# A state-space scan kernel: the products of a row of y on four quarters of the PE array, and another order of all queues

**Trace summary.** The page is one execution under the profiler, slowest core; times in us unless marked ns, Lnnn a source line. Parts: engine busy times, 40 slices in busy tenths (PEclk is TensorE's granted clock), DMA queues, the critical chain, the costliest instruction groups (busy, mean ns, idle before and its releaser), DMA issues.

```text
span 4464.3 us, 107346 instructions
## 1 busy us (share of the span) xinstructions
PE 4133.3 (93%) x40782; PEld 3523.2 (79%) x40782; DVE 3974.8 (89%) x7184; ACT 3057.8 (68%) x4483; POOL 3876.8 (87%) x2758
## 2 busy tenths in 40 slices
PE   0289999999999999999999999999999999999997
PEld 0268888888888888888888888888888888888886
DVE  8789999999999999999999999999999999999992
ACT  0067777777777777777776777777777777777774
POOL 0179999999999999999999999999999999999986
PEclk9889999999999999999999999999999999999998
DMA  9301111111111111111111111111111111111101
GB/s 389 124 17 39 40 32 39 40 36 37 40 38 35 39 40 31 39 40 40 34 40 39 33 39 40 32 39 40 40 34 40 39 33 39 40 32 40 41 25 33
DMA packets 114762, 212.76 MB, mean 48 GB/s; under 512 B 19664, under 2 KB 86096, under 8 KB 111184
## 3 DMA queue, kind: packets, MB, share of 16 engines
q1 hardware_dynamic: 114256, 205.90, 15.2%
HBM read 155.50 MB, written 50.33 MB: 46 GB/s over the span
## 4 chain that ended last, share of the span: by engine, by line
PE 89%; DVE 7%; issue 2%; DMA 1%; POOL 1%; ACT 0%; SPq 0%; DVEq 0%; POOLq 0%; ACTq 0%
PE conv L1108 21%; PE shared L1152 18%; PE shared L1108 18%; PE ybank L1247 9%; PE shared L1204 5%; PE ybank L1228 5%; PE shared L1194 4%; PE shared L1125 3%; PE shared L1260 2%; PE shared L1214 2%; DVE yboth L777 2%; DVE acc L829 2%; DVE acc L833 1%; PE shared L1181 1%; PE shared L1185 1%
## 5 line engine op out<-in xcount | busy, mean ns | idle before, releaser
L401 POOL TENSOR_TENSOR R<-dAs,cst 128x1024 fp32r<-128x1024 f32 x384 | 788.0, 2052 | 242.3 <-PE shared L1204 201.8
L829 DVE SCALAR_TENSOR_TENSOR acc<-conv,wcv,acc 128x504 f32<-128x504 f32 x1152 | 807.1, 728 | 79.1 <-PE conv L1108 73.7
L833 DVE SCALAR_TENSOR_TENSOR acc<-conv,wcv,acc 128x504 f32<-128x504 f32 x1152 | 801.6, 732 | 4.6
L480 POOL TENSOR_TENSOR yboth<-ya,yboth 128x512 f32<-128x512 f32 x384 | 492.9, 1284 | 69.6 <-ACT ya L556 63.4
L487 POOL TENSOR_TENSOR ylo<-yboth,yhi 128x768 fp32r<-128x768 f32 x256 | 471.9, 1855 | 61.9 <-ACT yhi L565 61.9
L424 POOL TENSOR_TENSOR L<-L,G 128x512 f32<-128x512 f32 x384 | 495.9, 1298 | 15.5 <-ACT L L655 8.7
L1108 PE MATMUL conv<-xhi,win_lo 128*128 128x512 f32 (+1 forms) x1344 | 409.4, 413 | 44.6 <-DVE xlo L979 24.0
L556 ACT ACTIVATE ya<-shared,bet,gam 128x512 f32<-128x512 f32 x384 | 298.0, 776 | 176.4 <-POOL yboth L480 120.0
L1247 PEld LDWEIGHTS ybank<-Xboth,L 64*64 64x64 f32 x12288 | 374.0, 135 | 42.0 <-issue 34.2
L1247 PE MATMUL ybank<-Xboth,L 64*64 64x64 f32 x12288 | 400.4, 220 | 0.0
L565 ACT ACTIVATE yhi<-yboth 128x768 fp32r<-128x768 f32 x256 | 209.7, 843 | 275.3 <-PE shared L1152 216.6
(11 more groups left out here) (133 smaller groups left out, 10734.7 us busy)
## 6 DMA issues: line engine op xcount, KB each, us to landing
xt<-in_x_channels_dram SPq DMA_DIRECT2D x64, 768.0 KB, 4.7
xres<-in_x_dram SPq DMA_DIRECT2D x512, 96.0 KB, 2.5
out_dram<-xres SPq DMA_DIRECT2D x512, 96.0 KB, 2.2
yboth<-in_x_channels_dram SPq DMA_DIRECT2D x8, 2048.0 KB, 9.8
acc<-in_x_channels_dram SPq DMA_DIRECT2D x8, 2048.0 KB, 9.7
Xboth<-in_x_channels_dram SPq DMA_DIRECT2D x8, 2048.0 KB, 9.8
yboth<-in_L_conv_W_in_dram SPq DMA_DIRECT2D x2, 790.0 KB, 9.2
Xboth<-in_W_out_dram SPq DMA_DIRECT2D x1, 1152.0 KB, 9.1
```

Of the source, the lines that this page charges most:

```text
L401: pool.tensor_tensor(R[:, :, :, :].rearrange("p s h l -> p (s h) l"), a, tri.unsqueeze(1).to_broadcast([128, 16, W]), ALU.mult).then_inc(s ...
L480: pool.tensor_tensor(yz[:, m], ya[:, :], yz[:, m], ALU.mult).then_inc(sem["yp"], 1)
L829: return dve.scalar_tensor_tensor(out=a[:, :, 1:W], in0=s3[:, :, 0:W - 1], scalar=weight(ky, 0), in1=a[:, :, 1:W], op0=ALU.mult, op1=ALU.add)
L833: return dve.scalar_tensor_tensor(out=a[:, :, 0:W - 1], in0=s3[:, :, 1:W], scalar=weight(ky, 2), in1=a[:, :, 0:W - 1], op0=ALU.mult, op1=A ...
```

**Timings so far.**

| quantity | value |
|---|---|
| time, median of 3 runs | 4,467.96 us (4,466.85 to 4,468.51) |
| profiled execution: its time / span of its trace | 4,466.11 us / 4,464.3 us |
| TensorE matmul busy | 4,133.3 us, 93% |
| TensorE weight load busy | 3,523.2 us, 79% |
| VectorE busy | 3,974.8 us, 89% |
| GpSimd busy | 3,876.8 us, 87% |
| ScalarE busy | 3,057.8 us, 68% |
| chain of work that ended last, share by engine | PE 89%, DVE 7%, issue 2% |
| granted TensorE clock, mean | 0.99 |

**Task.**

```python
zxbcdt = gn(x) @ W_in                       # 384 -> 768 (z) + 768 (x) + 16 (B) + 16 (C) + 12 (dt)
dt  = softplus(dt + dt_bias)
xBC = silu(conv3x3_depthwise(xBC) + b_conv)
# per image, row (chunk) c and head h (12 heads of 64 channels, 16 states)
Y_diag = einsum('bclhn,bcshn,bhcls,bcshp->bclhp', C, B, L, x * dt)      # within the row
Y_off  = einsum('bclhn,bchpn,bhcl->bclhp', C, states, state_decay_out)  # from the state before it
y = Y_diag + Y_off + x * D
y = layernorm(y) * gamma + beta
out = x + (y * silu(z)) @ W_out
```

**Modification.** It has three parts. In `y_from_state` each matmul of 64 rows by 128 columns of the array becomes two of 64 by 64. In `y_in_row` the column half that a matmul uses is no longer its row half, but for `ybank[1]` the other one, so the four matmuls of a pair and head lie on four different quarters. `ybank[1]` then holds the two images in swapped partition halves, and `take_y` reads it in two additions of 64 partitions each; the semaphore `yv` counts 9 a row instead of 6, and `y_in_row` waits for `yo_mm`. And the calls of every queue, and `FILLS`, stand in another order.

```diff
-                for p in range(PR):
-                    for b in range(2):
-                        rows = slice(64 * b, 64 * b + 64)
-                        last = pe.matmul(ybank[b][:, 128 * p:128 * p + 128], CET[rows, p], Sbd[rows, p].rearrange("p h d -> p (h d)"),
-                                         start=(p == 0), stop=False, skip_group_check=True)
+                for p in range(PR):
+                    for b, i in ((0, 0), (1, 0), (0, 1), (1, 1)):
+                        rows, to = slice(64 * b, 64 * b + 64), 64 * (i ^ b)
+                        last = pe.matmul(ybank[b][to:to + 64, 128 * p:128 * p + 128], CET[rows, p, 64 * i:64 * i + 64],
+                                         Sbd[rows, p].rearrange("p h d -> p (h d)"), start=(p == 0), stop=False, skip_group_check=True)
...
+                wait(pe, "yo_mm", r, g + 1)
...
                         for i, b in ((0, 0), (1, 1), (0, 1), (1, 0)):
                             h = 2 * b + hh
-                            rows = slice(64 * i, 64 * i + 64)
+                            rows, to = slice(64 * i, 64 * i + 64), 64 * (i ^ b)
                             at = 128 * p + 64 * hh
-                            last = pe.matmul(ybank[b][rows, at:at + 64], L[rows, p, h], Xd[rows, slot, p, 64 * h:64 * h + 64],
+                            last = pe.matmul(ybank[b][to:to + 64, at:at + 64], L[rows, p, h], Xd[rows, slot, p, 64 * h:64 * h + 64],
                                              start=False, stop=True, skip_group_check=True)
...
+            def tokens_of(b):
+
+                if b == 0:
+                    return [(slice(0, 128), slice(0, 128))]
+                return [(slice(64 * i, 64 * i + 64), slice(64 - 64 * i, 128 - 64 * i)) for i in range(2)]
...
-                dve.tensor_tensor(y[:, :, at:at + 128], ybank[b][:, :].rearrange("p (a c) -> p a c", a=PR),
-                                  Xtok[:, slot, :, 128 * b:128 * b + 128], ALU.add).then_inc(sem["yv"], 1)
+                for dst, src in tokens_of(b):
+                    dve.tensor_tensor(y[dst, :, at:at + 128], ybank[b][src, :].rearrange("p (a c) -> p a c", a=PR),
+                                      Xtok[dst, slot, :, 128 * b:128 * b + 128], ALU.add).then_inc(sem["yv"], 1)
```

Of the new order, the end of a step of TensorE's queue before, and the start of a step after (the same calls, one row later by name):

```diff
-                y_transposed(r, 0)
-                y_transposed(r, 1)
-                c_channels(t, 0)
-                y_transposed(r, 2)
-                scan_state(r, 2)
-                conv_input(n, 2)
-                y_from_state(t, 0)
-                y_transposed(r, 3)
-                x_tokens(t, 0)
-                x_tokens(t, 1)
-                y_transposed(r, 4)
-                c_channels(t, 1)
...
+                y_transposed(q, 0)
+                conv_input(t, 2)
+                y_transposed(q, 1)
+                x_tokens(r, 0)
+                c_channels(r, 0)
+                y_transposed(q, 2)
+                x_tokens(r, 1)
+                y_transposed(q, 3)
                 conv_input(t, 3)
+                y_transposed(q, 4)
+                y_from_state(r, 0)
+                scan_state(r, 0)
                 y_transposed(q, 5)
+                c_channels(r, 1)
                 x_tokens(r, 2)
                 y_in_row(r, 0, 0)
-                y_in_row(r, 0, 1)
-                scan_state(r, 0)
                 decay_matrix(r, 2)
                 conv_input(t, 4)
+                y_in_row(r, 0, 1)
```

More of the change, by code:

```diff
@@ L107 @@
     sz=6, ya=6, xh=1, dtv=1, du=3, de=1, bc_act=2, xc_act=6, xk=6, L=6, cet=3, sbd=3, yh=4, bg=7,
-    xl=1, tap=42, tapb=14, dch=15, gb=3, yv=6, bst=12, ss=3, agg=4, yn=4, ot=4,
+    xl=1, tap=42, tapb=14, dch=15, gb=3, yv=9, bst=12, ss=3, agg=4, yn=4, ot=4,
     xn=2, R=6, Mv=6, be=3, ce=3, xd=3, xD=3, sd=3, rs=4, yp=6, ylo=4,
@@ L114 @@
 FILLS = [
[9 rows of a table removed]
-    ("cet", 1, 0, "cet", 2),
[10 rows of a table added]
 ]
@@ L349, in _ @@
             for j, k, n, t, r, q, o in steps():
-                load_residual(r, 1)
[L351 to L358, removed]
+                store(q, 0)
+                load_residual(q, 2)
+                load_x(k)
+                store(q, 2)
+                store(q, 1)
+                load_residual(q, 3)
+                store(q, 3)
+                load_residual(r, 0)
+                load_residual(r, 1)
             for s in range(2):
@@ L490, in _ @@
             for j, k, n, t, r, q, o in steps():
+                decay_steps(q, 5)
+                masked(q, 2, 0)
+                x_dt(q, 2)
                 masked(q, 2, 1)
+                x_D(q, 2)
                 decay_steps(r, 0)
-                x_D(q, 2)
+                decay_state(q, 2)
                 scale_BC(q, 2, "be")
+                scale_row(n)
                 decay_steps(r, 1)
-                decay_state(q, 2)
                 for m in range(0, 4):
                     ln_scale(q, m)
-                scale_row(n)
+                decay_steps(r, 2)
+                decay_state(r, 0)
                 masked(r, 0, 0)
-                decay_steps(r, 2)
                 scale_BC(r, 0, "ce")
+                masked(r, 0, 1)
                 gated(q, 0)
-                masked(r, 0, 1)
+                scale_BC(r, 0, "be")
                 gated(q, 1)
-                scale_BC(r, 0, "be")
+                scale_BC(r, 1, "ce")
                 gated(q, 2)
-                scale_BC(r, 1, "ce")
+                x_dt(r, 0)
                 gated(q, 3)
-                x_dt(r, 0)
                 gated(q, 4)
-                decay_state(r, 0)
+                scale_BC(r, 2, "ce")
                 gated(q, 5)
-                scale_BC(r, 2, "ce")
+                x_D(r, 0)
                 gated_low(q, 0)
@@ L517, in _ @@
                 decay_steps(r, 3)
+                masked(r, 1, 0)
                 gated_low(q, 2)
-                x_D(r, 0)
                 gated_low(q, 3)
@@ L522, in _ @@
                 x_dt(r, 1)
-                masked(r, 1, 0)
+                x_D(r, 1)
                 scale_BC(r, 1, "be")
+                decay_state(r, 1)
                 masked(r, 1, 1)
-                x_D(r, 1)
                 decay_steps(r, 4)
[L528 to L531, removed]
         @block.scalar
@@ L631, in take_x @@
                 wait(act, "xk_mm", r, j + 1)
-                wait(act, "yv", r, 2 * g - 2)
+                wait(act, "yv", r, 3 * g - 3)
                 wait(act, "xd", r, g - 1)
@@ L684, in _ @@
             for j, k, n, t, r, q, o in steps():
-                for m in range(0, 3):
+                softplus_exp(t)
+                silu_bc(r)
+                begin_row(t, BC)
+                exp_decay(r, 0)
+                state_blocks(r, 0)
+                decays(r)
+                begin_row(t, 0)
+                for m in range(0, 4):
                     ln_normalise(q, m)
                 exp_decay(r, 1)
-                ln_normalise(q, 3)
-                decays(r)
-                begin_row(t, 0)
                 affine(q, 0)
@@ L693, in _ @@
                 affine(q, 1)
-                take_cet(r, 0)
-                affine(q, 2)
                 begin_row(t, 1)
                 silu_conv(r, 1)
-                affine(q, 3)
+                affine(q, 2)
                 take_x(r, 0)
                 take_x(r, 1)
+                affine(q, 3)
+                take_cet(r, 0)
+                begin_row(t, 2)
                 affine(q, 4)
                 silu_conv(r, 2)
-                begin_row(t, 2)
                 take_cet(r, 1)
                 affine(q, 5)
+                gated_high(q, 0)
+                begin_row(t, 3)
+                gated_high(q, 1)
+                state_blocks(r, 1)
                 take_x(r, 2)
[L707 to L710, removed]
                 exp_decay(r, 2)
                 gated_high(q, 2)
+                silu_conv(r, 3)
+                gated_high(q, 3)
+                silu_conv(r, 4)
+                gate(r, 0)
                 take_x(r, 3)
-                gated_high(q, 3)
-                gate(r, 0)
-                silu_conv(r, 4)
                 gate(r, 1)
+                gate(r, 2)
                 begin_row(t, 4)
                 exp_decay(r, 3)
-                gate(r, 2)
                 gate(r, 3)
+                begin_row(t, 5)
+                gate(r, 4)
                 silu_conv(r, 5)
+                x_hi(n)
+                state_blocks(r, 2)
                 take_x(r, 4)
-                state_blocks(r, 1)
-                gate(r, 4)
-                x_hi(n)
                 gate(r, 5)
-                begin_row(t, 5)
+                exp_decay(r, 4)
                 take_x(r, 5)
-                exp_decay(r, 4)
-                state_blocks(r, 2)
+                exp_decay(r, 5)
                 take_dt(n)
-                exp_decay(r, 5)
                 take_cet(r, 2)
[L735 to L739, removed]
         @block.vector
@@ L954, in y_statistics @@
                     return
-                wait(dve, "yv", r, 2 * g + 2)
```

(136 more changed lines are left out.)

**Forecast.** TensorE was taken to bound the steady stretch, busy 4,062.68 of 4,180 us, its work hardly changing; a third of its 117 us idle time saved gave 4,468 - 38 = 4,430 us, range 4,290 to 4,495.

**After the run.** About level: a run takes 0.24% less time than it did.

The changed kernel takes 4,456.16 us, the median of 10 runs (4,454.34 to 4,463.61); the kernel before takes 4,468.19 us beside it (10 runs, 4,465.84 to 4,469.46). The ratio is 0.9976, with a 95% interval of 0.9966 to 0.9985: 12 us faster, and clear of noise. The profiled execution took 4,456.84 us, its span is 4,455.0 us.

The account below looks back on a forecast made before the run.

Parts of the forecast that it names:

- four quarters would leave TensorE's work as it is: In-row product stays near 2.05 us and state product near 1.06 us, since pace follows weight-load width.
- The rival that the prediction gave one chance in three: In-row product on four quarters overlaps weight loads: about 18 ns an instruction, 172 us less TensorE work; one chance in three.
- VectorE gets 130 us more, off the path: One more addition per group, 192 of 675 ns, lifts VectorE to about 3,908 us in the stretch, still under TensorE.
- the new order takes a third of TensorE's 117 us of idle time: Moved residuals, transposes of y and bank rota cut TensorE's idle time between 220 and 4,400 us, saving 38 us.
- The wait for the residual: TensorE's largest wait, before a transpose of C needing a residual's bank: about 1.7 us a row, 106.8 us in 61 rows.
- with overlapping quarters VectorE's busy time would be the bound, near 4,310 us: If in-row loads overlap, TensorE loses 172 us and VectorE's 3,908 us bounds the stretch; one chance in three.

**Why the prediction was wrong in its steps and its size.**

Forecast was 4,430 us, faster by 38 us, with a range of 4,290 to 4,495 us; measured was 4,456.16 us, faster by 12. The direction and the range hold, the size does not, and the steps behind it do not either.

The main cause of the outcome: with the new order in place the four quarters take 187 us of work from TensorE and are worth 171 us of time (4,626.8 us with the old products in that order, 4,456.2 us with the new ones); but that order by itself costs 159 us (4,626.8 against 4,467.8 us for the old order with the old products). The difference, 12 us, is what was measured. The order can't be left out either: the old order with the new products takes 4,525.7 us.

| products and additions | old order | new order |
|---|---|---|
| two quarters, one addition per bank | 4,467.8 us | 4,626.8 us |
| four quarters, one addition per bank | 4,423.7 us | 4,447.6 us |
| four quarters, split addition (the change) | 4,525.7 us | 4,456.2 us |

The middle line is no kernel to use: with one addition for `ybank[1]` the two images of each pair stay swapped in half of the channels. The 4,423.7 us were taken beside a kernel before of 4,466.8 us. And 33 us or so of the 4,525.7 go with TensorE's clock, which falls to its lower level in every second row of that kernel (rows of 67.1 us with a fall, 66.0 without), 14 times in the one with 4,423.7 us, and hardly in the others.

- *That four quarters would leave TensorE's work as it is, because the pace goes by the width of the weight load.* This step failed. The in-row product fell from 31 to 17 ns an instruction with loads of 64 columns in both kernels, and the two products keep TensorE busy 464.75 us instead of 619.00. After the change the state product has the same 64-wide loads and takes 32 ns with 128 moving columns. So with all four quarters in use the pace follows the moving columns: twice the columns, about twice the time (17 and 32 ns). The evidence was a coincidence: 67 ns for a load of 128 columns with 16 moving ones, and 68 ns for a load of 128 with 128 moving ones on two quarters. The Trainium skill, "TensorEngine Tiling (Array Packing)", section Tiling Modes, says that different tiles can do their weight loads and their matmuls in parallel; the trace agrees, since 64-wide loads follow each other every 17 ns where 32 ns had looked like their price. The rival that the prediction gave one chance in three, that the quarters overlap their loads, had this part right: it said 18 ns and 172 us; it was 17 ns, and 154 us of busy time (183 with the order left alone).
- *That VectorE gets 130 us more, off the path.* The size was 152 us (395.7 less 244.0), near enough. But whether they lie on the path depends on the order: in the old one they cost 102 us (4,423.7 to 4,525.7), some of it through TensorE's clock, in the new one 8.5 us (4,447.6 to 4,456.2), where the two intervals still overlap. VectorE's sum was also misjudged: 3,908 us was forecast for the stretch from 220 to 4,400 us, 3,703 were measured, as one kind of short instruction on 48 elements alone fell from 271.1 to 85.2 us.
- *That the new order takes a third of TensorE's 117 us of idle time.* This step failed. The wait for the residual did go, but the order by itself costs 159 us where it was to save 38, and in the changed kernel the idle time of the stretch grew to 213 us, in waits for ScalarE and VectorE. The forecast of 38 us saved, against 12 measured, came from this step and the first alone, which failed in opposite directions: the products gave much more than nothing, and the order took much where it was to give.
- *That with overlapping quarters VectorE's busy time would be the bound, near 4,310 us.* That rival failed at its second half. No engine's sum is the bound after the change: 84 us less of VectorE, by one addition less per group, gave 8.5 us, and 163 us less of GpSimd, with half of its multiplication of x by D left out, gave 4 us, while 0.96 us of delay at one place of GpSimd's queue cost 0.93 us in every row, 60 us in all. That delay came from exchanging two neighbouring calls of GpSimd. What bounds, by the chain of waits, is a ring of hand-offs over one row: 47 us of TensorE, about 17 us in GpSimd's queue, then ScalarE, with chains of nearly the same length through VectorE and ScalarE beside it.

Still open is which link would have to be shortened first. No run shortened GpSimd's part of the ring together with the chains beside it; that these are nearly tied is read from that exchange, from the small effect of one addition less per group and of a lighter GpSimd, and from the chain of waits, which takes GpSimd in one row and VectorE in the next. Both of those lighter kernels also changed the time of VectorE's short instructions, by 58 and 50 us for the kind above, so neither took away one thing alone. It is also not shown which of the moved calls makes the new order cost 159 us with the old products.

**What to carry to other kernels.**

Price a change of products and a change of order apart, in a table of two by two: here the new products with the split additions were worth 171 us in one order and -58 in the other (179 and 43 without the split), and the sum of 12 us tells of neither. When the busiest engine gets lighter, look in the timeline for the chain that closes over one period and ask which of its links are not on that engine; the sums of busy time say nothing of it. Look at the granted clock of each run as well before a difference is put down to an engine. And before a pace is put down to weight loads, compare two groups with the same load width and different numbers of moving columns, not two that differ in both.

**What the runs showed of the hardware.**

- Float32 matmuls of 64 by 64 with 64 moving columns: 31 ns an instruction on two quarters, 17 ns on four. With 128 moving columns on four quarters: 32 ns.
- A VectorE addition over 64 partitions by 512 elements takes 685 ns, one over 128 partitions 675: splitting by partitions doubles the price.
- In the old order with the new products, TensorE sat idle for 1.36 and 1.39 us shortly behind each other, and the granted clock of the stretch from 1,035 to 1,040 us, where the second gap ends, was 0.66: it had fallen from 2.4 to 1.2 GHz, and four transposes of 128 columns took 1.06 instead of 0.60 us. In the rows between, the same two gaps (1.35 and 1.38 us) were followed by no fall; no run shows what makes the difference.
- The same VectorE instruction on 48 elements took 1,059 ns on average before and 333 ns after, with single ones between 194 and 2,609 ns after. It isn't the order alone: in the new order it took 751 ns with the old products and 558 ns with one addition per bank. The Trainium skill, "GPSIMD Engine Reference", section Specifications, says that GpSimd's SBUF interfaces are shared with VectorE and contend with VectorE instructions that are in a 2-port performance mode or have two SBUF inputs. The traces fit that, with the long ones ending about when an instruction of GpSimd ends (a 1.78 us one ended at 2,420.55 us before, and GpSimd began its next at 2,420.45), but no run here took GpSimd's instruction away to show it.
